# Reordering the first and last groups of an attention kernel, and the start-up loads of x and W0

### Which function is being tuned?

```python
base = einsum('btd,od->bto', x, W)
logits = einsum('btd,ed->bte', x, Wr) + 5.0 * one_hot(language)
gates = softmax of the two largest logits, put back on their experts
x = x + base + 2.0 * einsum('bter,bte,eor->bto', einsum('btd,erd->bter', x, A), gates, B)
q, k, v = x @ Wq.T, x @ Wk.T, x @ Wv.T          # 32, 8 and 8 heads of 128
q, k = rope(rmsnorm(q)), rope(rmsnorm(k))       # positions start at cache_seqlens
k_all, v_all = concat(k_cache[block_table], k), concat(v_cache[block_table], v)   # 640 keys
scores = q @ k_all.T / sqrt(128), masked beyond cache_seqlens in the cache
x = x + (softmax(scores) @ v_all) @ Wo.T
```

### Which lines change?

1. The score banks. bK and bW become one tensor of two banks, so that a second place for scores (`bS2`) exists. In the last group (63) the odd heads go there, and a head's scores wait only for the reading of the head before the last one.
2. The last group has a list of its own on TensorE, ScalarE and VectorE. Scores of heads 1 and 2 come directly one after the other, ahead of the values of group 62, and the last output product of group 62 comes before the last probability turn.
3. The first group. ScalarE takes `k_new_hi` and `q_T_hi` one step earlier, VectorE takes `q_T_lo` before `head_min` of head 3, and TensorE turns row 7 of x (`x1_T(7)`) after three probability turns, not after one.
4. The start. SyncE issues x's rows 4 to 7 between W0's parts instead of behind them and behind `ints` and `reals`, which now come last; ScalarE and VectorE split W0 later and in that order.

```diff
--- before.py
+++ after.py
@@ -140,8 +140,16 @@
         bS = two_banks[:, :].rearrange("p (a n) -> p a n", a=2)[:, :, 0:KEYS // 2]
         halves = [two_banks[:, 0:512], two_banks[:, 512:1024]]
         bT = [ps("bT0", [P, 512]), ps("bT1", [P, 512])]
-        bQ, bK, bO, bW = (ps(n, [P, 512]) for n in ("bQ", "bK", "bO", "bW"))
+        bQ, bO = (ps(n, [P, 512]) for n in ("bQ", "bO"))
+        bKW = ps("bKW", [P, 1024])
+        bK, bW = bKW[:, 0:512], bKW[:, 512:1024]
+
+        bS2 = bKW[:, :].rearrange("p (a n) -> p a n", a=2)[:, :, 0:KEYS // 2]
         bKn = bK[:, 2 * HD:3 * HD]
+
+        LAST = GROUPS - 1
+        pair_bank = [bK[:, 0:2 * HD], bW[:, 0:2 * HD]]
+        last_bank = [halves[0], halves[1], bQ[:, :], bO[:, :]]
         cost, sint = bQ[:, :], bK[:, :]
 
         scores_done, q_done, kv_done = (sem(n) for n in ("scores_done", "q_done", "kv_done"))
@@ -252,11 +260,6 @@
 
             return view[:, at((s // PAIRS + 1) % 2), a, at(s % PAIRS), :].rearrange("p k t n -> p (k t n)")
 
-
-        LAST = GROUPS - 1
-        pair_bank = [bK[:, 0:2 * HD], bW[:, 0:2 * HD]]
-        last_bank = [halves[0], halves[1], bQ[:, :], bO[:, :]]
-
         def there(t, j, d):
 
             return not isinstance(t, int) or 0 <= 2 * t + j + d < GROUPS
@@ -277,15 +280,17 @@
                 sp.dma_start(w0raw[c], w0[c]).then_inc(w0_in[c], 16)
 
             load_x_row(0)
+            load_x_row(2)
+            load_x_row(4)
             load_w0(0)
-            load_x_row(2)
+            load_x_row(5)
             load_w0(1)
+            load_x_row(6)
             load_w0(2)
+            load_x_row(7)
             load_w0(3)
             sp.dma_start(ints[:, :], whole).then_inc(whole_in, 16)
             sp.dma_start(reals[:, :], real).then_inc(real_in, 16)
-            for b in range(4, ROWS):
-                load_x_row(b)
             sp.dma_start(lbraw, lb).then_inc(lb_in, 16)
             for i in range(NF):
                 wait(sp, w0_lo, i - NKV + 1)
@@ -491,10 +496,12 @@
                     pe.wait_ge(kc_lo, g + 1)
                     pe.wait_ge(kn_lo, g + 1)
                     pe.wait_ge(qT_lo, g + 1)
-                wait(pe, min_done, REP * g + h)
+                last = isinstance(g, int) and g == LAST
+                wait(pe, min_done, REP * g + h - (1 if last and h else 0))
+                to = bS2 if last and h % 2 else bS
                 qh = [qT[:, m, a, h, :] for a in range(2)]
                 for i in range(2):
-                    last = mm3(bS[:, i, :], qh, [kT[:, m, a, i * KEYS // 2:(i + 1) * KEYS // 2] for a in range(2)],
+                    last = mm3(to[:, i, :], qh, [kT[:, m, a, i * KEYS // 2:(i + 1) * KEYS // 2] for a in range(2)],
                                True, True)
                 last.then_inc(scores_done, 1)
 
@@ -619,15 +626,16 @@
                            [part_of(woT, kv, a, h) for a in range(2)], True, True)
                 last.then_inc(op_done, 1)
 
-            def turn(t, wqkv_on, wo_on, j0=0):
-                for j in range(j0, 2):
+            def turn(t, wqkv_on, wo_on, j0=0, j1=2):
+                for j in range(j0, j1):
                     scores(t, j, 0)
                     if isinstance(t, int) and t == 0:
                         probs_T(0, 0, 2)
-                        x1_T(7)
                     out_proj(t, j, 3, False, -2)
                     probs_T(t, j, 3, -1)
                     probs_T(t, j, 4, -1)
+                    if isinstance(t, int) and t == 0:
+                        x1_T(7)
                     q_proj(t, j, wqkv_on)
                     scores(t, j, 1)
                     values(t, j)
@@ -694,17 +702,17 @@
             turn(STEPS, False, True)
             with pe.Fori(STEPS + 1, TURNS - 1) as t:
                 turn(t, False, False)
-            turn(TURNS - 1, False, False)
+            turn(TURNS - 1, False, False, 0, 1)
 
             def last_values(i):
 
                 if i == 0:
-                    pe.wait_ge(kn_lo, GROUPS)
+
+                    pe.wait_ge(min_done, REP * GROUPS)
                     pe.wait_ge(p_lo, UNITS * LAST + 3)
                     pe.wait_ge(vn_split, GROUPS)
                     pe.wait_ge(vc_split, GROUPS)
                 else:
-                    pe.wait_ge(qT_lo, GROUPS)
                     pe.wait_ge(p_lo, UNITS * GROUPS)
                 for c in range(TILES):
                     last = mm3(pair_bank[i], [vs[:, LAST % 2, a, c, :] for a in range(2)],
@@ -720,9 +728,23 @@
                 mm3(last_bank[h], [ot[:, a, h, :] for a in range(2)],
                     [part_of(woT, KVH - 1, a, h) for a in range(2)], True, True).then_inc(op_done, 1)
 
-            out_proj(TURNS, 0, 3, False, -2)
-            probs_T(TURNS, 0, 3, -1)
-            probs_T(TURNS, 0, 4, -1)
+            scores(TURNS - 1, 1, 0)
+            out_proj(TURNS - 1, 1, 3, False, -2)
+            probs_T(TURNS - 1, 1, 3, -1)
+            probs_T(TURNS - 1, 1, 4, -1)
+            scores(TURNS - 1, 1, 1)
+            scores(TURNS - 1, 1, 2)
+            probs_T(TURNS - 1, 1, 0)
+            values(TURNS - 1, 1)
+            scores(TURNS - 1, 1, 3)
+            probs_T(TURNS - 1, 1, 1)
+            out_proj(TURNS - 1, 1, 0, False)
+            probs_T(TURNS - 1, 1, 2)
+            out_proj(TURNS - 1, 1, 1, False)
+            out_proj(TURNS - 1, 1, 2, False)
+            probs_T(TURNS - 1, 1, 3)
+            out_proj(TURNS - 1, 1, 3, False)
+            probs_T(TURNS - 1, 1, 4)
             last_values(0)
             last_values(1)
             for h in range(REP):
@@ -782,21 +804,15 @@
             nc.scalar.activation(spare, half[:, 0:1], ACT.Exp)
             x_hi(0)
             activations(0)
-            w0_take(0)
-            activations(1)
-            w0_take(1)
-            activations(2)
-            w0_take(2)
-            activations(3)
-            w0_take(3)
-            activations(4)
             x_hi(1)
-            activations(5)
+            for b in range(1, 4):
+                activations(b)
+            for c in range(KT):
+                activations(4 + c)
+                w0_take(c)
             x_hi(2)
-            activations(6)
             x_hi(3)
             lb_take()
-            activations(7)
             for b in range(4, ROWS):
                 x_hi(b)
             for i in range(NF):
@@ -928,13 +944,13 @@
                 values_cache_hi(0, 0)
                 q_out(0, 0)
                 q_square(0, 0)
+                k_new_hi(0, 0)
                 exps(0, 0, 1)
-                k_new_hi(0, 0)
                 x1_hi(4)
                 x1_hi(5)
                 k_cache_hi(0, 0)
+                q_T_hi(0, 0)
                 exps(0, 0, 2)
-                q_T_hi(0, 0)
                 values_new_hi(0, 0)
                 probs_hi(0, 0, 0)
                 exps(0, 0, 3)
@@ -1013,15 +1029,26 @@
             turn(STEPS, False, True)
             with act.Fori(STEPS + 1, TURNS - 1) as t:
                 turn(t, False, False)
-            turn(TURNS - 1, False, False)
+            turn(TURNS - 1, False, False, 0, 1)
 
             def last_o_hi(i):
                 act.wait_ge(pv_done, LAST + i + 1)
                 act.wait_ge(op_done, REP * LAST)
                 take(ot[:, 0, 2 * i:2 * i + 2, :].rearrange("p h n -> p (h n)"), pair_bank[i]).then_inc(o_hi, 1)
 
-            probs_hi(TURNS, 0, 3, -1)
-            probs_hi(TURNS, 0, 4, -1)
+            probs_hi(TURNS - 1, 1, 3, -1)
+            probs_hi(TURNS - 1, 1, 4, -1)
+            exps(TURNS - 1, 1, 0)
+            values_cache_hi(TURNS - 1, 1)
+            exps(TURNS - 1, 1, 1)
+            exps(TURNS - 1, 1, 2)
+            o_hi_out(TURNS - 1, 1)
+            probs_hi(TURNS - 1, 1, 0)
+            probs_hi(TURNS - 1, 1, 1)
+            exps(TURNS - 1, 1, 3)
+            probs_hi(TURNS - 1, 1, 2)
+            probs_hi(TURNS - 1, 1, 3)
+            probs_hi(TURNS - 1, 1, 4)
             last_o_hi(0)
             last_o_hi(1)
 
@@ -1144,10 +1171,11 @@
                 rest(x1_place(b)[:, 1, :], turned_bank[b], x1_place(b)[:, 0, :]).then_inc(c_xlo, 1)
 
             x_lo(0)
+            x_lo(1)
             for c in range(KT):
                 w0_rest(c)
-            for b in range(1, 4):
-                x_lo(b)
+            x_lo(2)
+            x_lo(3)
             lb_rest()
             route_logits()
             first_largest(oh1, m1, (4, 5))
@@ -1175,7 +1203,8 @@
                     dve.wait_ge(rq_ready, g + 1)
                 wait(dve, pT_done, UNITS * (g - 1) + h + 2)
                 hold(dve)
-                nc.vector.tensor_tensor_reduce(out=pr[:, h, :].rearrange("p (a n) -> p a n", a=2), in0=bS,
+                src = bS2 if isinstance(g, int) and g == LAST and h % 2 else bS
+                nc.vector.tensor_tensor_reduce(out=pr[:, h, :].rearrange("p (a n) -> p a n", a=2), in0=src,
                                                in1=mask[:, m, :].rearrange("p (a n) -> p a n", a=2),
```

(29 more changed lines are left out.)

### What does the profiler show before the change?

How to read it: one execution, slowest core, us unless ns; L and a number is a source line. 1 busy time by engine, 2 the same in 40 slices (tenths; PEclk the granted TensorE clock), 3 DMA queues, 4 the chain that set the end, 5 groups by cost and what they waited for, 6 DMA issues and landing times.

```text
span 1121.7 us, 28930 instructions
## 1 busy us (share of the span) xinstructions
PE 1110.6 (99%) x6655; PEld 992.2 (88%) x6655; DVE 880.7 (79%) x1863; ACT 731.6 (65%) x1679; POOL 715.9 (64%) x895
## 2 busy tenths in 40 slices
PE   8999999999999999999999999999999999999997
PEld 8888898899899889889889889889988988988986
DVE  6687787787787787788788778778778778778776
ACT  5677666666666666666766666666666666666663
POOL 6777667667667666666666766766766766565560
PEclk9999999999999999999999999999999999999999
DMA  7665444443443444443444344344344444334320
GB/s 237 219 186 144 124 109 109 119 120 97 126 121 97 119 120 104 126 116 102 124 118 117 102 125 120 97 120 120 96 128 119 100 120 120 91 101 118 101 73 30
DMA packets 199626, 132.79 MB, mean 118 GB/s; under 512 B 153640, under 2 KB 157992, under 8 KB 199600
## 3 DMA queue, kind: packets, MB, share of 16 engines
q1 hardware_dynamic: 194048, 114.90, 37.8%
q0 software_dynamic: 5120, 16.78, 5.3%
q10 hardware_dynamic: 432, 0.80, 0.2%
HBM read 123.99 MB, written 8.40 MB: 118 GB/s over the span
## 4 chain that ended last, share of the span: by engine, by line
PE 97%; DVE 1%; DMA 1%; issue 1%; SPq 0%; ACT 0%; DVEq 0%; ACTq 0%
PE bT L583 12%; PE bO L427 9%; PE bO L428 9%; PE bO L429 9%; PE bQ L429 8%; PE bQ L427 8%; PE bQ L428 8%; PE two_banks L428 7%; PE two_banks L429 7%; PE two_banks L427 7%; PE bK L427 3%; PE bK L429 3%; PE bK L428 3%; PE bW L558 2%; PE bK L570 1%; DMA acc<-in_xt 1%
## 5 line engine op out<-in xcount | busy, mean ns | idle before, releaser
L735 ACT ACTIVATE pt<-bT 128x512 fp32r<-128x512 f32 x321 | 190.7, 595 | 201.4 <-PE bT L583 201.4
L1178 DVE CUSTOM_DVE_ANT_0 pr<-two_banks,mask,small 128x640 f32<-128x640 f32 x256 | 225.4, 881 | 56.3 <-PE two_banks L429 51.3
L1040 DVE TENSOR_TENSOR pt<-bT,pt 128x512 fp32r<-128x512 f32 x321 | 220.2, 687 | 45.6 <-ACT pt L735 39.1
L872 ACT ACTIVATE pr<-pr,small 128x640 f32<-128x640 f32 x256 | 211.2, 825 | 2.6 <-DVE small L1178 2.6
L1507 POOL TENSOR_SCALAR small<-small 128x1 f32<-128x1 f32 x64 | 15.0, 234 | 252.5 <-ACT kwork L865 252.2
L583 PE MATMUL bT<-ident,pr 128*128 128x128 f32 x1280 | 171.3, 273 | 0.3 <-DVE pt L1040 0.3
L427 PE MATMUL two_banks<-kT,qT 128*128 128x320 f32 x512 | 162.9, 318 | 1.6 <-DVE qT L1040 0.8
L428 PE MATMUL two_banks<-kT,qT 128*128 128x320 f32 x512 | 158.0, 309 | 0.0
L429 PE MATMUL two_banks<-kT,qT 128*128 128x320 f32 x512 | 157.7, 308 | 0.0
L583 PEld LDWEIGHTS bT<-ident,pr 128*128 128x128 f32 x1280 | 147.1, 140 | 9.4 <-DVE pt L1040 0.6
L427 PE MATMUL bO<-pt,vs 128*128 128x512 f32 x315 | 123.3, 391 | 0.7 <-DVE acc L1200 0.7
(11 more groups left out here) (286 smaller groups left out, 2817.4 us busy)
## 6 DMA issues: line engine op xcount, KB each, us to landing
xs<-xT_scratch SPq DMA_DIRECT2D x62, 512.0 KB
kraw<-in_kc SPq DMA_DIRECT2D x1024, 16.0 KB
mask<-mask_scratch SPq DMA_DIRECT2D x64, 256.0 KB, 3.8
rope<-rope_scratch SPq DMA_DIRECT2D x62, 256.0 KB, 4.0
wraw<-in_wo SPq DMA_DIRECT2D x31, 256.0 KB, 2.6
wraw<-in_wq SPq DMA_DIRECT2D x28, 256.0 KB, 2.6
wraw<-in_wkv SPq DMA_DIRECT2D x28, 128.0 KB, 2.4
out<-acc SPq DMA_DIRECT2D x8, 256.0 KB, 2.7
```

The lines of the kernel that those rows point to most:

```text
L735: return nc.scalar.activation(dst, src, ACT.Copy)
L872: nc.scalar.activation(pr[:, h, :], pr[:, h, :], ACT.Exp, bias=mins[:, h:h + 1], scale=-1.0, accum_out=sums[:, m, h:h + 1]).then_inc(exp_d ...
L1040: return nc.vector.tensor_tensor(dst, src, hi.bitcast(FP32), ALU.subtract)
L1178: nc.vector.tensor_tensor_reduce(out=pr[:, h, :].rearrange("p (a n) -> p a n", a=2), in0=bS, in1=mask[:, m, :].rearrange("p (a n) -> p a n ...
```

### How fast was the old version?

| what | value |
|---|---|
| median of 3 runs | 1124.83 us (1123.85 to 1124.88) |
| the profiled execution's own time | 1123.59 us |
| its span in the trace | 1121.7 us |
| PE busy | 1110.6 us (99%) |
| DVE, ACT, POOL busy | 880.7, 731.6, 715.9 us (79%, 65%, 64%) |
| granted TensorE clock | 1.00 |
| the chain that ended last | PE 97%, DVE 1%, DMA 1%, issue 1% |
| 0 to 10 us, 10 to 20 us | PE busy 8.16, 8.95 us; DMA share 0.83, 0.85 |
| 60 to 80 us | PE busy 18.55 us |
| 1090 to 1100 us, 1105 to 1110 us | PE busy 8.69, 4.38 us; DVE busy 9.53, 4.27 us |

### Did it help?

The edit hardly moved the run time (+0.47%).

| | us |
|---|---|
| before, median of 6 | 1123.73 (1123.19 to 1124.88) |
| changed, median of 6 | 1129.05 (1128.73 to 1129.92) |
| ratio, 95% interval | 1.0047 (1.0037 to 1.0058): half a percent slower, clear of the noise |
| span of the profiled executions | 1121.7 before, 1127.0 after |

PE busy is nearly the same (1113.3 against 1110.6 us). First, from the timeline of the changed kernel, the rows that answer to the earlier trace rows. Columns as there.

What follows compares the result with a forecast made beforehand. The prediction took TensorE, busy 99% of the span, as the bound. From 1124.8 us, less 1.5 at the tail, plus 1.0 at the start, it summed to 1124.3 and predicted 1124.2 us, range 1121.7 to 1126.6.

Steps and rivals of the forecast that it cites:

- The start-up gain is waited away at the routing: Start: the 1.68 us wait for row 4 goes, but turning gated products at 25.79 us still hangs on VectorE's routing chain.
- GpSimd and SyncE get about 2.5 us later: Start: `ints` and `reals` land behind 1 MB more, so GpSimd, the mask store and SyncE's issues move about 2.5 us later.
- That lateness costs TensorE about 1.5 us, at the values of group 0: SyncE's late list ends in the store VectorE awaits at 68.13 us; group 0's values come late, costing TensorE about 1.5 us.
- the sum: Whole kernel: 1124.8 us, less 1.5 at the tail, plus 1.0 at the start, gives 1124.3 us.
- The first group's order drowns in a later join: First group: the new order removes a 0.79 us wait, but ahead of group 0's late values, so nothing is gained.
- The tail gains 1.5 us: Last group: the 0.5 us score-bank wait and the later addition wait go; with restarts, 1.5 us gained.
- The strongest way to end slower: Start: the late gather of keys also blocks ScalarE near 29 us and layer 0's output, 1127 us; chance of slower 0.16.

### Why was the prediction wrong?

The main cause: the new load order makes SyncE's list 3.1 us late (mask store at 18.75 us, not 15.64), so the store of row 3 of the rope tables lands after VectorE wants to overwrite its buffer with group 0's q (`q_add`). VectorE waits 2.11 us and its two additions then take 2.87 us in place of 0.84; TensorE idles 4.34 us, and its clock drops to 1.2 GHz for a while. A single wait that makes SyncE as late in the kernel before costs 5.7 us (1129.55 against 1123.85); issuing that one store first in the changed kernel brings it from 5.3 to 1.0 us above the kernel before (1124.88 us).

- **The total.** Forecast was 1124.2 us, between 1121.7 and 1126.6, with no change the likeliest: 0.6 us under the 1124.8 that it took for the kernel before. Measured were 1129.05 against 1123.73 us, 5.3 us slower.
- **The start-up gain is waited away at the routing.** Right: the wait of 1.68 us for row 4 of x is gone, and the gated products are still turned at 25.77 us (before 25.79), after a wait of 1.44 us for VectorE. It is close to that in other executions too: in the profiled ones of the kernels with row 3's store first and with GpSimd held back they were turned at 24.79 us, 1.0 us earlier, but by layer 1's first product only 0.3 and 0.2 us of it were left (36.58 and 36.69 us, before 36.86).
- **GpSimd and SyncE get about 2.5 us later.** Right in kind, 3.1 us measured. 2.2 us stand at GpSimd's first cast. The rest grows on GpSimd, whose operations up to the mask took 6.1 us in place of 5.15 (12.66 to 18.72, 10.46 to 15.61 us); why they were longer was not tested.
- **That lateness costs TensorE about 1.5 us, at the values of group 0.** This is the step that failed. The lateness was followed only to the wait on a DMA that the trace of before showed, VectorE's 1.20 us at 68.13 us. That join had 1.7 us to spare: before, VectorE was done there at 69.42 us and TensorE began the values at 71.12. With row 3's store issued first and the rest of the list late, VectorE waited 1.63 us there and TensorE nothing. The loss came 20 us earlier, at `q_add`. That it waits for row 3's store is in the code, and the wait was met with little to spare; in the two kernels with the old start (the load order put back, and the last group's new list alone) it shows: VectorE waited 0.48 and 0.55 us for that store, and TensorE 0.29 and 0.38 us for the addition. So nearly all of the 3.1 us went through: the addition began 3.2 us later than before (48.95, not 45.77 us). When TensorE turned group 0's new k it was 0.6 us late, at group 0's q 5.1 us.
- **What the sum had no term for.** First, the two additions read two operands in SBUF while GpSimd subtracts two others. They took 1.39 and 1.48 us against 0.42 each, so 2.0 us more; with GpSimd held idle 0.43 and 0.42. The trace of before had such a pair already: the same operation of VectorE (L1255) took 1.38 us at 43.48 us beside GpSimd, and 0.34 us at 54.17. Second, the clock: at 0.50 of full speed the matmuls after the wait took 0.63 us in place of 0.40, which adds 1.5 us (5.1 us late at group 0's q, 6.6 at group 0's first scores). These three, the late start of 3.2 us, the stretching of 2.0 and the clock's 1.5, make up the 6.6 us by which the first scores were late in the profiled execution.
- **The first group's order drowns in a later join.** No gain came, but for another reason. The new order takes 0.9 us out up to group 1's first scores (6.6 to 5.7 us late) and loses 1.3 up to the values (5.7 to 7.0). VectorE's `q_T_lo` now stands before the last `head_min`, so the last exp, ScalarE's copy of the next probabilities and VectorE's rest behind it come later, and the fourth and fifth probability turns wait 0.53 and 1.42 us, with `x1_T(7)` no longer there to fill the time. This is read from the traces; no run moved `q_T_lo` or `x1_T(7)` alone. With the loads put back this order makes the kernel 1.1 us slower than without it (1123.10 and 1122.01 us), of which a trace shows 0.4.
- **The tail gains 1.5 us.** Right: 1.6 us in the trace, 1.75 us (1122.01 against 1123.76) with the tail's change alone.
- **The strongest way to end slower.** It was that the late gather of keys blocks ScalarE near 29 us and with it layer 0's output, 1127 us. The gather did hold ScalarE, 1.58 us before it took the keys at 30.77 us, but TensorE was only 0.2 us late at 37 us and 0.6 at 47. The kernel ended slower by another path, which the prediction did not name.

Two things stay open. With GpSimd held back until the addition was done, the changed kernel was 2.5 us above the kernel before in place of 5.3 (1126.34 us), but its ten executions spread from 1124.67 to 1130.11 us with their mean granted clock, 1.000 to 0.995, and the profiled one came to group 0's first scores no earlier than without. So how much of the 2.8 us is the shorter addition and how much the clock is not settled. And the store of row 3 is not all of the load order's cost: with that store first, the kernel was by the medians still 1.7 us slower than with the loads put back (1124.88 and 1123.10 us), and by the traces 0.9 us later at group 0's values, after waits for later stores and loads of the same late list. Whether loading `ints` and `reals` early would keep the gain was not tried.

### What carries over to other kernels?

When a change makes a queue's list later, read every wait on that list in the code, above all those that guard the reuse of a buffer, and ask of each how much time it had to spare. The profile names only the waits that held an engine up; a wait that is just met is invisible and is the first to break, while one that shows may have time to spare behind it, as VectorE's 1.20 us at 68.13 us had. Place the store that frees a shared buffer first in the list, and price a wait of some microseconds on TensorE with the slower clock behind it.

### What did the runs show of the hardware?

- VectorE operations of two SBUF operands stretch while GpSimd works on SBUF: 0.42 us became 1.39 and 1.48 us, beside GpSimd subtractions of 1.27 us each, and 0.43 us with GpSimd idle. The Trainium skill, page "SBUF — State Buffer", section "SBUF: two separate sides", says that the two engines share one port pair as an exclusive lock held for a whole instruction, for VectorE operations with two SBUF inputs against GpSimd ones that read SBUF. The trace agrees: what is added, 1.0 us each time, is somewhat less than one of GpSimd's instructions.
- After waits of 3.9 to 4.3 us, in the profiled executions of three kernels, TensorE was granted 0.50 of its clock, 1.2 GHz, for some microseconds of full work; with GpSimd held back until 56 us of the span, in the changed kernel with a mean of 0.77 already between 54 and 56. The other waits of TensorE in the start of the changed kernel, 1.44 us and less, left it at 1.00 in that trace. With GpSimd held back, one and the same kernel took 1124.67 to 1130.11 us, and the longer the time the lower was the execution's mean granted clock, from 1.000 down to 0.995. The Trainium skill, page "TensorE: Matmul & The Clock Gate", section "What's actually happening", describes a free-running monitor that lowers the clock after idleness, so that the moment varies from run to run. That spread would fit it; only one of the ten executions has a trace.
